# Feed-forward banks that change halves from tile to tile, statistics and operand sums reordered at the tile borders, and down weights stored by GpSimd

**Profiler page.** One profiled execution on the slowest core, in us unless ns is written; L12 is line 12 of the kernel. 1 busy time (PEld: TensorE's weight loads), 2 busy tenths in 40 slices (PEclk: granted clock), 3 DMA queues, 4 the chain that ended last, 5 costly groups with the idle time before them and its releaser, 6 DMA issues.

```text
span 1619.0 us, 31582 instructions; the slowest of 8 cores (1593.8 to 1619.0 us)
## 1 busy us (share of the span) xinstructions
PE 1387.3 (86%) x10368; PEld 622.0 (38%) x10368; DVE 1130.4 (70%) x1730; ACT 670.1 (41%) x1234; POOL 571.1 (35%) x748
## 2 busy tenths in 40 slices
PE   2778898898796559988788999898999988999994
PEld 1334444444343224333333444343444333444442
DVE  2257767767857867665766878857788757778846
ACT  1565665665563324333213544312544312544312
POOL 2166667567655435653124200015200014300005
PEclk9999999999897679999899999989999989999997
DMA  8799989999959548998357744447744446744446
GB/s 145 149 212 239 251 235 213 245 233 222 249 130 283 169 134 208 237 247 268 104 192 247 233 158 143 159 167 263 220 158 139 167 163 222 249 170 145 131 160 205
DMA packets 145599, 318.30 MB, mean 197 GB/s; under 512 B 46112, under 2 KB 81952, under 8 KB 145440
## 3 DMA queue, kind: packets, MB, share of 16 engines
q1 hardware_dynamic: 131984, 291.63, 57.0%
q0 software_dynamic: 13456, 24.65, 10.7%
HBM read 257.51 MB, written 74.97 MB: 205 GB/s over the span
## 4 chain that ended last, share of the span: by engine, by line
PE 60%; DVE 13%; DMA 10%; issue 7%; POOL 6%; SPq 2%; ACT 1%; DVEq 0%; POOLq 0%; ACTq 0%
PE ps L791 28%; PE ps L851 13%; PE ps L670 7%; PE ps L663 4%; DMA dn_s<-poutb 3%; DMA yld<-y_s 2%; DMA xin<-x 2%; DVE stF L1028 2%; PE ps L640 1%; DVE hs L1161 1%; PE ps L649 1%; DVE ob L1048 1%; DVE stZ L1028 1%; DVE st L1028 1%; DVE aoT L1099 1%
## 5 line engine op out<-in xcount | busy, mean ns | idle before, releaser
L791 PE MATMUL ps<-xS,ring 128*128 128x512 bf16 x1920 | 467.9, 385 | 35.1 <-DVE cd L1277 18.1
L791 PEld LDWEIGHTS ps<-xS,ring 128*128 128x128 bf16 x1920 | 176.1, 98 | 296.2 <-issue 121.9
L851 PE MATMUL ps<-ring,hs 128*128 128x512 bf16 x960 | 223.6, 393 | 12.1 <-DVE hs L1161 12.1
L791 PE MATMUL ps<-xB,ring 128*128 128x512 bf16 x768 | 202.4, 387 | 0.0
L496 POOL TENSOR_SCALAR mvF<-mvF 128x1 f32<-128x1 f32 x32 | 24.9, 777 | 477.1 <-DVE mvF L1031 475.8
L670 PE MATMUL ps<-w_o,aoT 128*128 128x512 bf16 x512 | 136.7, 415 | 44.9 <-DVE aoT L1099 43.9
L970 ACT COPY gpost<-ps 128x512 f32<-128x512 f32 x96 | 56.3, 587 | 235.9 <-PE ps L791 235.3
L851 PEld LDWEIGHTS ps<-ring,hs 128*128 128x128 bf16 x960 | 95.8, 101 | 130.7 <-issue 29.2
L663 PE MATMUL ps<-xlnT,w_q 128*128 128x512 bf16 x512 | 121.6, 383 | 7.2 <-ACT v_tm L909 7.1
L894 ACT ACTIVATE pex<-ps,nmx 128x64 bf16<-128x64 f32 x512 | 117.2, 327 | 14.7 <-DVE nmx L1090 14.7
L791 PEld LDWEIGHTS ps<-xB,ring 128*128 128x128 bf16 x768 | 76.4, 99 | 94.6 <-issue 7.0
(11 more groups left out here) (104 smaller groups left out, 2129.6 us busy)
## 6 DMA issues: line engine op xcount, KB each, us to landing
ring<-gu_s SPq DMA_DIRECT2D x96, 896.0 KB, 6.5
ring<-dn_s SPq DMA_DIRECT2D x48, 896.0 KB, 5.5
xin<-x SPq DMA_DIRECT2D x64, 256.0 KB, 7.9
xres<-x SPq DMA_DIRECT2D x64, 256.0 KB, 5.5
y_s<-ob SPq DMA_DIRECT2D x32, 512.0 KB, 6.3
y<-cd SPq DMA_DIRECT2D x64, 256.0 KB, 4.9
gu_s<-pout SPq DMA_DIRECT2D x48, 320.0 KB, 7.1
yres<-y_s SPq DMA_DIRECT2D x26, 512.0 KB, 7.0
```

The lines of the kernel that those rows point to most:

```text
L791: mm = pe.matmul(psap[:, bank, :], ring[:, g % NRING, w0:w0 + 128], rhs, start=(k == 0 and M not in ("M7", "M6")), stop=(k == 3), skip_gro ...
L851: mm = pe.matmul(psap[:, bank, :], lhsT, ring[:, g % NRING, r * 512:(r + 1) * 512], start=(c == 0 and M not in ("M7", "M6")), stop=(c == 1 ...
```

**Starting point.**

| | before |
|---|---|
| time, median of 3 (us) | 1620.53 (1617.09 to 1621.38) |
| the profiled execution's own time (us) | 1620.52 |
| its span, slowest core, and the range of the cores (us) | 1619.0 (1593.8 to 1619.0) |
| granted clock of TensorE, lowest to highest core | 0.934 to 0.948 |
| TensorE busy (us) | 1387.3 (86%) |
| VectorE busy (us) | 1130.4 (70%) |
| ScalarE busy (us) | 670.1 (41%) |
| GpSimd busy (us) | 571.1 (35%) |

**Computes.**

```python
def reference(x, Wq, bq, Wdown, bdown, Wup, bup, Wout, bout, w_gate, w_up, w_down):
    # x: (4, 8192, 1024) f32; weights of the feed-forward part are int32 in -127..127
    x = x + _layernorm(_L0_attn_ref(_layernorm(x), Wq, bq, Wdown, bdown, Wup, bup, Wout, bout))
    x = x + _layernorm(_L0_ffn_ref(_layernorm(x), w_gate, w_up, w_down))
    return x
def _L0_ffn_ref(x, w_gate, w_up, w_down):      # DIM 1024, HIDDEN 3072, SCALE 1/127
    gate = einsum('bsd,hd->bsh', x, w_gate * SCALE)
    up = einsum('bsd,hd->bsh', x, w_up * SCALE)
    h = silu(gate) * up
    return einsum('bsh,dh->bsd', h, w_down * SCALE)
```

**Change tried.** Four things change in the feed-forward part. In odd tiles every PSUM bank of it is taken from the other half (b0, X and Y), and the first two up blocks of a tile wait for single evictions of the tile before, bank by bank, where they waited for all of them. The first down product of a tile waits for 10 of the 11 hidden blocks first, and for the last at its tenth step. The first loads of the next tile's rows are issued at ring slot 20, where it was 26; VectorE takes their statistics at up blocks 18 and 20 (both at 21 before), ScalarE applies the first at block 22, and the third operand sum goes ahead of a group of transformed inputs' sums and statistics. GpSimd issues the stores of the down weights itself.

```diff
-            def down_store(i):
-                ...
                     if not (t == 0 and k < NRING):
                         piece(PIECES * t + k)
-                    if t == 0 and 5 <= k < 21:
-                        for i in range(3 * (k - 5) // 2, 3 * (k - 4) // 2):
-                            down_store(NPREP_A + i)
...
-                        for i in {26: (0, 1), 28: (2, 3), 30: (4, 5), 33: (6, 7)}.get(k, ()):
+                        for i in {20: (0, 1), 28: (2, 3), 30: (4, 5), 33: (6, 7)}.get(k, ()):
                             f_load(8 * (t + 1) + i)
...
                 gp.tensor_tensor(o[:, 4, :], q[:, 0, :], q[:, 2, :],
                                  ALU.add).then_inc(S["g_prep"], 1)
+                sem = S["dout%d" % (i % 2)]
+                c, hf = divmod(i - NPREP_A, 2)
+                gp.dma_start(dn_s[:, 12 + c:84:60, hf, :], q[:, 0:4:3, :]).then_inc(sem, 16)
+                gp.wait_ge(S["g_prep"], i + 1)
+                gp.dma_start(dn_s[:, c, hf, :], o[:, 0, :]).then_inc(sem, 16)
+                gp.dma_start(dn_s[:, 24 + c:72:12, hf, :], o[:, 1:5, :]).then_inc(sem, 16)
                 if i + 3 < NPREP:
                     if i >= NPREP_A + 1:
                         wait_down_stored(gp, i - NPREP_A - 1)
...
-                    b0 = 4 * (u % 2)
+                    b0 = 4 * ((u + t) % 2)
...
-                            if u < 2 and t > 0:
-                                pe.wait_ge(S["d_d"], 24 * t)
-                                pe.wait_ge(S["d_a"], 12 * t)
+                            if u == 0 and t > 0:
+                                pe.wait_ge(S["d_d"], 24 * (t - 1) + 12 + mi + 1)
+                            elif u == 1 and t > 0:
+                                pe.wait_ge(S["d_d"], 24 * (t - 1) + 16 + 2 * mi + 2)
...
-                    s0 = 0 if M in ("M4", "M1", "M7", "M5") else 4
+                    s0 = (0 if M in ("M4", "M1", "M7", "M5") else 4) ^ (4 * (t % 2))
...
-                                pe.wait_ge(S["u_h"], 11 * (t + 1))
+                                pe.wait_ge(S["u_h"], 11 * t + 10)
...
                         for c in range(12):
+                            if M == "M4" and tb == 0 and c == 10:
+                                pe.wait_ge(S["u_h"], 11 * (t + 1))
...
+                    if t + 1 < FT and u == 22:
+                        f_apply(8 * (t + 1))
+                X, Y = 4 * (t % 2), 4 - 4 * (t % 2)
                 nf = 8 * (t + 1) if t + 1 < FT else None
                 if nf:
-                    f_apply(nf)
                     f_apply(nf + 1)
...
-                    if t + 1 < FT and u == 21:
-                        f_stats(8 * (t + 1))
-                        f_stats(8 * (t + 1) + 1)
+                    if t + 1 < FT and u in (18, 20):
+                        f_stats(8 * (t + 1) + u // 2 - 9)
...
                 if nf:
-                    f_evict(nf + 2, 3)
-                    f_evict(nf + 3, 2)
+                    f_evict(nf + 2, X + 3)
+                    f_evict(nf + 3, X + 2)
+                dve.wait_ge(S["d_m"], 28 * t + 8)
+                hsum(t, 2)
+                if nf:
                     f_sums(nf // 2 + 1)
                     f_stats(nf + 4)
                     f_stats(nf + 5)
-                dve.wait_ge(S["d_m"], 28 * t + 8)
-                hsum(t, 2)
```

More of the change, by code:

```diff
@@ L858, in _ @@
                             e = ("M4", "M2", "M7", "M6").index(M)
-                            bank = (7 if M in ("M4", "M7") else 3) - (tb - 1)
+                            bank = ((7 if M in ("M4", "M7") else 3) - (tb - 1)) ^ (4 * (t % 2))
                             if M == "M4":
@@ L1000, in _ @@
                     act.wait_ge(S["d_m"], 28 * t + tb + 1)
-                    act.copy(cd[:, tb, 0:512], psap[:, tb, :]).then_inc(S["d_a"], 1)
+                    act.copy(cd[:, tb, 0:512], psap[:, X + tb, :]).then_inc(S["d_a"], 1)
                 if nf:
@@ L1006, in _ @@
                     act.wait_ge(S["d_m"], 28 * t + 8 + tb + 1)
-                    act.copy(cd[:, 4 + tb, 512:1024], psap[:, tb, :]).then_inc(S["d_a"], 1)
+                    act.copy(cd[:, 4 + tb, 512:1024], psap[:, X + tb, :]).then_inc(S["d_a"], 1)
                 if nf:
@@ L1012, in _ @@
                     act.wait_ge(S["d_m"], 28 * t + 16 + tb + 1)
-                    act.copy(cd[:, tb, 512:1024], psap[:, 4 + tb, :]).then_inc(S["d_a"], 1)
+                    act.copy(cd[:, tb, 512:1024], psap[:, Y + tb, :]).then_inc(S["d_a"], 1)
                 if nf:
@@ L1215, in _ @@
                 if nf:
-                    f_evict(nf, 7)
-                    f_evict(nf + 1, 6)
+                    f_evict(nf, Y + 3)
+                    f_evict(nf + 1, Y + 2)
                     f_sums(nf // 2)
@@ L1231, in _ @@
                         dve.wait_ge(S["yo1"], 32 * 4 * t)
-                    dve.tensor_tensor(cd[:, 4 + tb, 0:512], psap[:, 4 + tb, :],
+                    dve.tensor_tensor(cd[:, 4 + tb, 0:512], psap[:, Y + tb, :],
                                       cd[:, tb, 0:512], ALU.add).then_inc(S["d_d"], 1)
                 if nf:
-                    f_evict(nf + 2, 3)
-                    f_evict(nf + 3, 2)
+                    f_evict(nf + 2, X + 3)
[3 more added lines that the diff above has]
+                if nf:
                     f_sums(nf // 2 + 1)
@@ L1244, in _ @@
                     dve.tensor_tensor(cd[:, 4 + tb, 512:1024], cd[:, 4 + tb, 512:1024],
-                                      psap[:, 4 + tb, :], ALU.subtract
+                                      psap[:, Y + tb, :], ALU.subtract
                                       ).then_inc(S["d_d"], 1)
@@ L1251, in _ @@
                     dve.tensor_tensor(cd[:, tb, 0:512], cd[:, tb, 0:512],
-                                      psap[:, tb, :], ALU.add).then_inc(S["d_d"], 1)
+                                      psap[:, X + tb, :], ALU.add).then_inc(S["d_d"], 1)
                 if nf:
-                    f_evict(nf + 4, 7)
-                    f_evict(nf + 5, 6)
+                    f_evict(nf + 4, Y + 3)
+                    f_evict(nf + 5, Y + 2)
                     f_sums(nf // 2 + 2)
@@ L1264, in _ @@
                     dve.tensor_tensor(cd[:, 4 + tb, 512:1024], cd[:, 4 + tb, 512:1024],
-                                      psap[:, 4 + tb, :], ALU.add).then_inc(S["d_d"], 1)
+                                      psap[:, Y + tb, :], ALU.add).then_inc(S["d_d"], 1)
                     z_stats(8 * t + tb, 24 * t + 12 + tb + 1)
                 if nf:
-                    f_evict(nf + 6, 3)
-                    f_evict(nf + 7, 2)
+                    f_evict(nf + 6, X + 3)
+                    f_evict(nf + 7, X + 2)
                     f_sums(nf // 2 + 3)
@@ L1275, in _ @@
                     dve.tensor_tensor(cd[:, tb, 512:1024], cd[:, tb, 512:1024],
-                                      psap[:, tb, :], ALU.add).then_inc(S["d_d"], 1)
+                                      psap[:, X + tb, :], ALU.add).then_inc(S["d_d"], 1)
                     dve.tensor_tensor(cd[:, tb, 0:512], cd[:, tb, 0:512],
-                                      psap[:, tb, :], ALU.subtract).then_inc(S["d_d"], 1)
+                                      psap[:, X + tb, :], ALU.subtract).then_inc(S["d_d"], 1)
                     z_stats(8 * t + 4 + tb, 24 * t + 16 + 2 * tb + 2)
```

**After the run.** The kernel now needs 3.5% less time.

The kernel takes 1562.49 us after the change (median of 4, 1558.86 to 1563.46) against 1618.81 us before (median of 4, 1613.27 to 1621.38): a ratio of 0.9652, 95% interval 0.9621 to 0.9684, so about 56 us less. In some executions the cores of one die run at a lower clock and take longer; they are left out of all times and ratios here.

The account below looks back on a forecast made before the run. TensorE was taken to set the pace in the feed-forward part, with its stalls left to win. Border gains of 56 us plus 8 for tile 0 minus 6 gave 58 us, for 1562 us, range 1538 to 1590.

Parts of the forecast that it names:

- The swap of the halves: Three tile borders: a tile's first blocks need only banks emptied earlier, ending TensorE's cd waits; 18.1 + 3 x 2.4 = 25 us.
- A stall costs twice: TensorE after a wait: 24 matmuls took 8.09 us against 5.34 in full stride, 2.75 us from a lower granted clock.
- The operand sum ahead of the statistics: Third operand sum no longer stands behind statistics that wait for a load: 12.1 + 3 x 2.6 = 20 us.
- The step from up to down in tiles 1 and 2: Earlier statistics and the later wait for hb take this step away: 7.6 + 2 x 2 = 11.5 us.
- Tile 0: Up-weight stalls end, but gain doubtful with DMA engines 0.92 busy and down weights still to be written; gain 8 us.
- strongest way to the other side: GpSimd's down preparation stretches by 60 us or more, first down stage waits; about 1630 us; slower overall given 0.07.
- The 6 us taken back for VectorE and ScalarE running closer: Deduction from the summed gain because VectorE and ScalarE run closer behind TensorE; 6 us.
- The three border terms: Gains on the path from swapped halves (25 us), earlier operand sum (20) and up-to-down step (11.5); 56 us together.

**Why the prediction was right in its sum, and where it was not.**

**Direction and main cause.** The prediction said that TensorE's stalls at the tile borders are on the path and that the change takes them away, for 1562 us. The kernel took 1562.49. The main cause is that TensorE no longer waits for VectorE at the three borders. The stages from tile 0's down stage to tile 3's up stage sum to 736.8 us before and 686.4 after (medians of the cores), 50.4 of the 56 us; TensorE's waits there for the last evictions of cd (18.1 us), for the operand sum hs (12.1) and for the hidden tile hb (13.9) are all zero after.

**The swap of the halves, forecast at 25 us.** Right. With fixed halves and the old border waits put back the kernel took 1586.3 us, 24 more, the stages between the first down stage and the last up stage 21.7 more, and the wait for cd was 18.3 us again. VectorE's last evictions of a tile now run while TensorE is in the next tile's first up blocks, in the other half: at the end of tile 0 TensorE starts them at 860.18 us, and VectorE's last eviction is this one:

```profile
865.89 0.68 DVE L1279 TENSOR_TENSOR cd<-cd,ps 128x512 f32<-128x512 f32 x1
```

**A stall costs twice.** Right in kind. In the window just after the 6.27 us wait in tile 0 the granted clock was 0.50, that is 1.2 GHz, and 1.00 (2.4 GHz) again some us later. Two rows by window of the kernel before (PE, PEld, DVE, ACT, POOL, clock, DMA share, GB/s):

```profile
780.00:784.00 4.00, 3.51 (x9) 1.34 (x10) 3.90 (x8) 2.18 (x2) 0.00 (x0) 0.50 0.45 144
...
794.50:799.80 5.30, 5.30 (x25) 2.25 (x23) 5.20 (x6) 0.59 (x1) 0.13 (x1) 1.00 0.53 173
```

The Trainium skill (TensorE: Matmul & The Clock Gate, Part 1: The HAM clock gate) gives 426.7 ns from one 512-column matmul to the next in the cold state and 215.7 ns in the warm one. The trace agrees at both: just after that wait the weight loads came 0.43 us apart, and twelve matmuls in full stride, from 788.87 to 791.46 us, took 216 ns each.

**The operand sum ahead of the statistics, forecast at 20 us.** The mechanism was right, the size was not. With the old order back, the wait for hs was 11.0 us again and the kernel took 1580.0 us: 18 more by medians, 14 by the ratios, 11.5 in the three down stages. The term was mis-sized: it counted 2.6 us of slow matmuls behind each wait. The kernel before had that (7.81 and 7.97 us for 24 matmuls behind the first two waits, 5.34 in full stride), but with the order alone put back the 24 took 7.03 us, 1.7 over.

**The step from up to down in tiles 1 and 2, forecast at 11.5 us.** Right: with earlier loads, split statistics and the later wait for hb undone in tiles 1 to 3, the kernel took 1572.1 us, 10 more, and the wait for hb was 8.4 us. The three parts were undone together, so their shares are not shown. (The wait for the last hidden block stands ahead of the eleventh of the first group's twelve matmuls.)

**Tile 0, forecast at a gain of 8 us.** This step failed in the profiled execution. The median core's up stage of tile 0 took 181.4 us before and 181.5 after, and the profiled slowest core's went from 181.0 to 183.9. One execution does not fix the size: with the halves, the operand sum or the later tiles' step put back, which leaves this stage as it is, it took 175.1, 178.1 and 177.1 us. So the gain was between nothing and 6 us. The weight waits of 14.5 us did end, but one wait took their place, 18.7 to 30.7 us by core and 29.6 on the slowest. GpSimd's three store issues add 2.07 us to a step that was 5.27 us long; its steps came to 6.45 us, and the down weights, without which the down stage can't start, were ready 24 us later than before (last step through at 770.2 against 745.9). The prediction had named a longer preparation as its strongest way to the other side, by 60 us or more because GpSimd's stores would queue with its loads, yet gave the tile a gain all the same. The preparation grew by 28 us, and not for that reason: GpSimd waited less for its stores (21.2 us against 41.2), and what lengthened it was the time of the store issues, 49.7 us where the prediction had 42. Three runs bound it. With two of three operand computations left out on GpSimd from its third step on, so that it has less to do, the kernel took 1545.2 us, and this stage 162.4. With the stores back on SyncE it took 1564.5, the same within the intervals: one hold-up is exchanged for another. With ScalarE's first application moved back it took 1561.2, and the wait turned into one of 29.1 us for the ring of down weights.

The Trainium skill (DMA: Bandwidth & Descriptors, Issuing engines are not separate DMA queues) says that another issuing engine saves only the issuer's time, since all transfers share the same 16 engines. The trace agrees for this stage: with the stores issued by GpSimd the DMA share from 640 to 720 us was 0.99 to 1.01, and the largest of the three stores landed after 7.3 us (median) where it took 5.9 from SyncE.

**The 6 us taken back for VectorE and ScalarE running closer.** One such wait of note was seen on the slowest core, 2.8 us for ScalarE early in tile 1; the other cores had at most 0.6. That the sum came out exact is luck. The three border terms measured 10 to 11, 14 to 18 and 22 to 24 us one at a time, 46 to 53 together where 56 stood, so the deduction of 6 covered their excess and not the waits that it was meant for. The 8 us of tile 0 did not come in the profiled execution. On its slowest core, whose span fell by 57.6 us, the border stages gave 54.9, tile 0's up stage cost 2.9, the last down stage gave 1.3 (93.3 to 92.0), and 4.4 came from a feed-forward part that began earlier (595.1 against 599.5 us), behind a part of the program that was not changed.

**What to carry to other kernels.**

Read a tile border from TensorE's waits, and price each stall with the slow matmuls behind it; then ask which buffers the next tile truly needs, and swap halves so that the last evictions of one tile hide under the first blocks of the next. Keep an engine's operand for TensorE ahead of work that waits for a load. Before transfers are moved to another issuer, add their issue time to that engine's step and look at what stands behind its last step: here SyncE was unblocked, but GpSimd was ready 24 us later, and with the stores on either engine the kernel took the same time within the intervals (1562.5 and 1564.5 us).

**What was not expected of the hardware.**

Issuing a store kept GpSimd busy 0.56 us (64 KB), 0.75 us (128 KB) and 0.76 us (256 KB), so the three of a step cost nearly as much as two of its 512-column operations (1.15 us each). With a DMA share of 0.96 to 1.01 from 620 to 720 us TensorE still ran at 20.00 of 20 us in every window: full DMA engines alone starved nobody. With the same stores back between SyncE's ring loads the share was no higher (0.87 to 0.98), and TensorE waited 16.4 us for up weights in tile 0. What starved it in the kernel before was thus where the stores stood, in the queue of the weight loads.
